# Summing edge rows by source: a sort and plain gathers in place of adding scatters

## The chip, the cores and the metric

The kernel runs on one core of a Trainium2 chip. The metric is the device time of one execution in microseconds (us). TensorE (PE in the profile; PEld is its weight load), VectorE (DVE), ScalarE (ACT), GpSimd (POOL) and SyncE (SP) each run their own instruction stream and meet at semaphores. GpSimd issues the indirect DMAs (one row of DRAM per partition, 128 rows in an instruction); SyncE and ScalarE issue the plain ones.

## The reference, cut to what matters

6250 nodes of 256 channels, 100000 edges (given in the order of `dst`), 128 attributes per edge. Of the two layers, these parts bear on the change:

```
# layer 0: two convolutions over the edges, in each
agg = segment_sum(edge_weight[:, None] * h[src], dst)   # sorted by dst
# layer 1
out_deg = segment_sum(ones, src)
edge_proj = edge_attr @ W_sum + b_sum
sum3d = segment_sum(edge_proj, src)                     # not sorted by src
```

The kernel sums the 128 attributes by `src` first and applies `W_sum` to the sums. Layer 0 also has a mixing stage and 8 sparse experts, layer 1 a mix over the graph and an FFN with attention over a second, larger edge list, which has a sort of its own.

## The kernel before

**Stages in order, with the tags by which the trace shows them.** `set_up` (chunk tables from `dst`); `in` (norm, first weights, 49 tiles of 128 nodes in fours of tiles, `over_fours`); `a1` (`aggregate`: first segment sum by `dst`); `n1` (`dense_and_norms`); `rc` (`rows_from_channels`); `a2` (second `aggregate`); a short `prefix`; `n2`; `mg` (`mix_and_gate_stage`); `dp` (`dispatch`); `e` (`sparse_experts`, 56 groups of tokens); `pc` (`pairs_and_channels`); then stages that the change leaves alone. Each stage is a block: all engines leave one before they enter the next.

**The edge sums, class `EdgeSums`, run beside these stages.** The 100000 edges are 784 chunks of 128, in 98 groups of `B = 8` chunks. For a group SyncE loads the chunk's source numbers, copied to all partitions, and the edge rows (`load`, 512 KB each). VectorE compares every pair of edges in a chunk (`make_equal`, L535); TensorE multiplies that 128x128 matrix with the edge rows (`sum_half`, L562), so that each edge's row holds the sum of all edges of the chunk with its source; ScalarE copies the banks out (`evict_half`, L572); VectorE lets only the first of equal edges keep its node's row (`choose_rows`, L544 to L550); and GpSimd adds the 128 rows into one of four DRAM tables `sums_d` with an indirect DMA that adds (`scatter`, L590):

```
nc.gpsimd.indirect_dma_start(self.out_d[q], bass.IndirectOffsetOnAxis(
    ap=self.row_i[n % 4][:, j:j + 1], axis=0), self.total[n % 4][:, j, 0:P + 1], None,
    compute_op=ALU.add).then_inc(self.landed[q], 16)
```

A table takes its next scatter only when its last has landed. The tables have a column 129 of ones, which gives `out_deg`. They are cleared by 24 DMAs of ScalarE in `set_up` and `in` (`EdgeOrder.clear`). Groups by stage: 1 in `set_up`, 24 in `in`, 6 in `n1`, 9 in `rc`, 6 in `n2`, 22 in `mg`, 3 in `dp`, 27 in `e`; none in `a1` and `a2`. GpSimd runs some two groups behind the others. In `pc` the four tables are loaded again (28 DMAs of 451.5 KB), TensorE adds them (`fold`, L2830, 4 matmuls for each of 49 tiles of 128 nodes; the trace shows each f32 matmul as two rows, here 392), VectorE adds the counts (L2900), and GpSimd gathers the experts' output rows (`pc_y`, L2787, 98 DMAs).

**`aggregate`** walks over 832 chunks of `dst`-sorted edges in 64 windows of `K = 13` steps. GpSimd gathers the step's 128 source rows (L694), at most 14 steps (`LEAD`) ahead of TensorE; VectorE makes a weighted pick matrix 8 steps ahead (`make_pick`, L707); TensorE multiplies (L741) into one of 7 banks; VectorE adds the bank to `acc` (L720) at a column that it loads into registers, 13 at a window's start. ScalarE and TensorE count destination degrees beside that (`CountBeside`, L791 to L825).

**`EdgeSort`** is a bitonic sort of 131072 words (128 partitions of 1024) for the edge list of layer 1: one exchange is two instructions of 128x512 (L876, L877); transposes (L883) and two trips through DRAM bring the partitions' bits into reach. `begin` runs the first `EARLY = 97` steps in `dp`, beside GpSimd's scatters of token rows (`y_rows_d`, L2145), `proceed` three more steps per group in `e`.

## Time and profile before

| | |
|---|---|
| median of 3 runs | 6399.2 us (6387.32 to 6408.03) |
| profiled execution | 6411.35 us, its span 6409.6 us |
| TensorE busy | 3983.4 us (62%), mean granted clock 0.77 of full speed |
| VectorE / ScalarE busy | 3147.4 us (49%) / 2383.1 us (37%) |
| GpSimd busy | 4118.4 us (64%) |

Engines overlap, so no share says what a stage is worth; the table of stages below and the waits in each do. Busy time of GpSimd is the time in which it writes an indirect DMA's descriptors, not that of the transfer; between two such instructions there is a gap that the profile calls issue.

### The profile page before, as it was taken

The page shows a single profiled execution, that of the slowest core. Times are in us where ns is not written, and L with a number is a line of the kernel's source. Part 1 is how long each engine was busy: PE and PEld are TensorE (multiplying, and loading weights), DVE is VectorE, ACT ScalarE, POOL GpSimd, SP SyncE. Part 2 cuts the span into 40 slices and gives each one's busy share as a digit, 9 for nine tenths or more (in the row PEclk, how much of TensorE's full clock was granted, in tenths as well). Part 3 has the DMA queues.
Part 4 walks back from the last instruction along what each step waited for, and adds up shares of the span by engine and source line. Part 5 has one row for each costly group of instructions (what it writes and reads, how often), then busy time and mean ns, then how long its engine had stood idle before and what let it go on. Part 6 is the DMA issues. An engine that isn't in the chain of part 4 may idle for free. (4 is left out here: it accounts for less than half of the span.)

```text
span 6409.6 us, 78108 instructions
## 1 busy us (share of the span) xinstructions
PE 3983.4 (62%) x20465; PEld 3349.5 (52%) x20465; DVE 3147.4 (49%) x8275; ACT 2383.1 (37%) x6816; POOL 4118.4 (64%) x3691
## 2 busy tenths in 40 slices
PE   5655555555664555555556507996775776777763
PEld 4545554454453554555545407885654564555552
DVE  5544444444423444444458776634473345535566
ACT  2225555555434555555544303343441111111112
POOL 5876666666686666666678767786675666666523
PEclk7767767767776777777776658998997898888886
DMA  8773232333373233232368756777663111212235
GB/s 243 143 180 100 87 87 87 88 87 88 78 157 81 86 87 88 86 88 86 87 112 169 143 181 125 170 148 192 156 133 83 38 40 46 52 40 51 51 120 173
DMA packets 704453, 695.04 MB, mean 108 GB/s; under 512 B 97760, under 2 KB 625342, under 8 KB 703444
## 3 DMA queue, kind: packets, MB, share of 16 engines
q0 software_dynamic: 248544, 320.79, 25.2%
q1 hardware_dynamic: 440688, 345.82, 17.8%
q10 hardware_dynamic: 14980, 25.87, 1.1%
q8 instruction: 73, 1.20, 0.1%
q14 instruction: 168, 1.38, 0.1%
HBM read 488.14 MB, written 203.98 MB: 108 GB/s over the span
## 5 line engine op out<-in xcount | busy, mean ns | idle before, releaser
L694 POOL DMA_INDIRECT a_msg<-h_d,a_idx x1664 | 1573.4, 946 | 941.2 <-issue 423.6
L741 PE MATMUL a_part<-a_pick,a_msg 128*128 128x128 f32 x6656 | 1325.0, 366 | 1029.0 <-issue 658.2
L741 PEld LDWEIGHTS a_part<-a_pick,a_msg 128*128 128x128 f32 x6656 | 1204.1, 271 | 1151.4 <-issue 1104.8
L590 POOL DMA_INDIRECT sums_d<-ss_total,ss_row_i x784 | 1273.4, 1624 | 414.8 <-issue 257.4
L720 DVE TENSOR_TENSOR acc<-acc,a_part 128x256 f32 x1664 | 700.9, 421 | 1428.0 <-remote 966.1
L3555 POOL DMA_INDIRECT es_edge<-gat_rows_d,el_idx x824 | 802.6, 974 | 481.6 <-issue 220.5
L707 DVE TENSOR_SCALAR a_pick<-ramp,conv_rel,conv_weight 128x128 f32<-128x128 f32 x1680 | 580.6, 346 | 0.2
L2505 ACT ACTIVATE cb_lent<-e_hp,e_b1c 128x256 f32<-128x256 f32 (+1 forms) x400 | 154.6, 469 | 1020.2 <-PE e_hp L2533 439.7
L2545 PE MATMUL e_yp<-cb_lent 128*128 128x256 f32 (+1 forms) x1568 | 412.1, 421 | 56.7 <-ACTq L2507 51.8
L2545 PEld LDWEIGHTS e_yp<-cb_lent 128*128 128x128 f32 (+1 forms) x1568 | 338.3, 217 | 121.9 <-ACTq L2507 54.2
L2533 PE MATMUL e_hp<-cb_lent 128*128 128x256 f32 (+1 forms) x1600 | 372.4, 390 | 19.8 <-issue 19.4
L2533 PEld LDWEIGHTS e_hp<-cb_lent 128*128 128x128 f32 x1600 | 312.1, 200 | 74.1 <-issue 29.7
L791 ACT ACTIVATE a1c_one_lo<-ramp,a1c_digits 128x128 bf16<-128x128 f32 x928 | 278.0, 387 | 133.7 <-remote 129.6
L791 ACT ACTIVATE a2c_one_lo<-ramp,a2c_digits 128x128 bf16<-128x128 f32 x928 | 278.0, 387 | 132.4 <-remote 117.3
L3763 PE MATMUL e_found<-ep_table,ep_one 128*128 128x392 bf16 x600 | 148.9, 362 | 209.4 <-DVE es_edge L3772 109.0
L673 ACT COPY a_idx<-conv_src 128x13 int32 (+1 forms) x132 | 26.6, 203 | 610.9 <-remote 406.6
L2474 DVE TENSOR_TENSOR cb_lent<-e_yp,cb_lent 128x512 f32<-128x512 f32 (+1 forms) x100 | 67.8, 678 | 368.3 <-DMA gm_x<-in_L_gnn_z_out,gm_out_i 219.8
L791 ACT ACTIVATE a2c_one_hi<-ramp,a2c_digits 128x64 bf16<-128x64 f32 x928 | 228.0, 333 | 3.8 <-issue 3.8
L791 ACT ACTIVATE a1c_one_hi<-ramp,a1c_digits 128x64 bf16<-128x64 f32 x928 | 227.8, 333 | 2.4 <-issue 2.4
L2244 PE MATMUL e_hp<-e_xT,e_wu 128*128 128x256 f32 x896 | 205.1, 382 | 3.7 <-ACT e_xT L2281 3.7
L3772 DVE SCALAR_TENSOR_TENSOR es_edge<-ramp,hots,e_found 128x392 f32<-128x392 f32 x164 | 101.6, 619 | 215.4 <-DMA gat_rows_d<-gm_none 135.1
L2254 PE MATMUL e_yp<-e_wd,e_hid 128*128 128x256 f32 x896 | 206.4, 384 | 1.0 <-DVEq L2339 1.0
(542 smaller groups left out, 6870.5 us busy)
## 6 DMA issues: line engine op xcount, KB each, us to landing
ss_key_row<-keys_d SPq DMA_DIRECT2D x98, 512.0 KB
ss_pay<-in_edge_attr SPq DMA_DIRECT2D x97, 512.0 KB
a_msg<-h_d,a_idx POOLq DMA_INDIRECT x1664
experts_d<-cb_lent SPq DMA_DIRECT2D x96, 256.0 KB
cb_lent<-experts_d SPq DMA_DIRECT2D x30, 512.0 KB
y_rows_d<-node_h SPq DMA_DIRECT2D x28, 512.0 KB
e_xs<-y_rows_d SPq DMA_DIRECT2D x56, 256.0 KB
out_rows_d<-e_ys SPq DMA_DIRECT2D x56, 256.0 KB
```

Source lines behind the costliest of these rows:

```text
L590: nc.gpsimd.indirect_dma_start(self.out_d[q], bass.IndirectOffsetOnAxis(ap=self.row_i[n % 4][:, j:j + 1], axis=0), self.total[n % 4][:, j, ...
L694: nc.gpsimd.indirect_dma_start(msg[(h % 2) * K + b][:], None, table, bass.IndirectOffsetOnAxis(ap=idx[h][:, b:b + 1], axis=0)).then_inc(ga ...
L707: nc.vector.tensor_scalar(pick[slot][:], k.ramp[:], rel[:, ds(s, 1)], weight[:, ds(s, 1)], ALU.is_equal, ALU.mult).then_inc(pick_ready, 1)
L720: nc.vector.tensor_tensor(acc[:, :, ds(at[b], P)], acc[:, :, ds(at[b], P)], part[b % BANKS][:, 0:2, :], ALU.add).then_inc(added, 1)
L741: mm = nc.tensor.matmul(part[b % BANKS][:, half, :], msg[(h % 2) * K + b][:, half * P:(half + 1) * P], pick[b][:], start=True, stop=True)
L791: nc.scalar.activation(one[a][:, j, :], self.k.ramp[:, 0:one[a].shape[2]], ACT.Square, bias=digits[:, a, j:j + 1], scale=-1.0)
L2244: mm = nc.tensor.matmul(hp[u][:, j, :], wu[u][:, (ci * H + j) * P:(ci * H + j + 1) * P], xT[u][:, ci, :], start=ci == 0, stop=ci == 1)
L2254: mm = nc.tensor.matmul(yp[:, a, :], hid[u][:, j, a * P:(a + 1) * P], wd[u][:, j * C:(j + 1) * C], start=j == 0, stop=j == H - 1)
L2505: nc.scalar.activation(hid[e % 2][:, j, 0:w], hp[e % 2][:, j, 0:w], ACT.Gelu, bias=b1[:, e * H + j:e * H + j + 1])
L2533: mm = nc.tensor.matmul(hp[e % 2][:, j, 0:w], w1[:, e, ci, j * P:(j + 1) * P], xT[u][:, ci, 0:w], start=ci == 0, stop=ci == 1)
L2545: mm = nc.tensor.matmul(yp[e % 2][0:r, a, :], hid[e % 2][:, j, a * P:a * P + r], w2[:, e, j, :], start=j == 0, stop=j == H - 1)
L3555: nc.gpsimd.indirect_dma_start(self.edge[:, j, :], None, self.table, bass.IndirectOffsetOnAxis(ap=self.idx[:, j:j + 1], axis=0)).then_inc( ...
```

## The change

The sums are taken in another order and by another mechanism.

**A second sort, class `SourceSort`.** Each edge becomes a word of source number and edge number; the steps of an `EdgeSort` put them in order of source. Step 1 runs in `in` and one step in each of phases 0 and 2 of the 12 fours (23 steps), the rest in `a1` at steps 3, 7 and 11 of each window, before the wait for TensorE's sum. There are 172 steps with 153 exchanges and 14 transposes, then 14 that unpack the words into row indices and run starts; with the slots that it lets pass while a trip through DRAM is under way it takes 61 of the 64 windows. There is no group work in `set_up`, `in`, `a1` and `a2`.

**`EdgeSums` in source order.** GpSimd gathers the edges' rows of a chunk by index (`gather`, 784 gathers of 128 rows of 512 bytes, three groups ahead). VectorE makes 8 pick matrices of 128x128 (`make_pick`) that send each edge's row to the first edge of its run; TensorE and ScalarE sum and evict a group in two halves, and SyncE stores the group's 8 chunks with one DMA of 512 KB to `edge_rows_d` (`store`). Groups by stage: 8 in `n1`, 8 in `rc`, 9 in `n2`, 30 in `mg`, 1 in `dp`, 42 in `e`. GpSimd, three ahead, issues 88, 64, 72, 240, 8 and 312 gathers there. Load DMAs, table clears and `choose_rows` are gone.

**In `pc`**, 28 small matmuls add up runs that go on past a chunk's end, 7 scatters with add put those into `edge_rows_d` (`join_chunks`), then 49 gathers fetch each node's row, spread over the turns from tile 16 on, and one matmul per tile turns it. No table is loaded.

**`SourceCount` in `a2`**: source degrees from comparisons on VectorE, two instructions per window whose ramp operand lies in a spare part of a PSUM bank, and 13 bf16 matmuls on TensorE. `prefix` turns them into each node's first row.

**The other sort**: `EARLY` 97 to 76, `proceed` two or three steps, its trips through DRAM later.

```diff
+    def gather(self, pool, first, last):
+
+        for n in range(first, min(last, self.GROUPS)):
+            b = n % self.RING
+            if n >= self.RING:
+                pool.wait_ge(self.summed, 2 * (n - self.RING) + 2)
+                pool.sem_inc(self.turn, 1)
+            for j in range(self.B):
+                self.nc.gpsimd.indirect_dma_start(self.pay[b][:, j, :], None, self.attr, bass.IndirectOffsetOnAxis(
+                    ap=self.edge[:, j, n:n + 1], axis=0)).then_inc(self.pay_in[b][j // 4], 16)
+
+    def make_pick(self, dve, n):
...
+        for half in (0, 1):
+            if n >= 2:
+                dve.wait_ge(self.summed, 2 * (n - 2) + half + 1)
+            for j in range(4 * half, 4 * half + 4):
+                made = self.nc.vector.tensor_scalar(self.pick[n % 2][:, j, :], self.k.ramp[:], self.begins[:, j, n:n + 1],
+                                                    None, ALU.is_equal)
+            made.then_inc(self.picked, 1)
...
+    def store(self, sp, n):
+
+        b = n % self.RING
+        sp.wait_ge(self.evicted, 2 * n + 2)
+        sp.dma_start(self.rows_d[n * self.B * P:(n + 1) * self.B * P, :].rearrange("(b p) f -> p b f", p=P),
+                     self.total[b][:]).then_inc(self.stored[b], 16)
...
-        self.nc.vector.tensor_tensor(self.equal[b % 2][:], self.key_row[b][:],
-                                     self.key[:, ds(n * B, B)].unsqueeze(2).broadcast_to([P, B, P]),
-                                     ALU.is_equal).then_inc(self.equal_made, 1)
...
-            if nth:
-                pool.wait_ge(self.landed[q], 16 * nth)
-            if j == Q - 1 and n:
-                pool.sem_inc(self.spent, 1)
-            if j == 0:
-                pool.wait_ge(self.rows_ready, n + 1)
-                pool.sem_inc(self.turn, 1)
-            nc.gpsimd.indirect_dma_start(self.out_d[q], bass.IndirectOffsetOnAxis(
-                ap=self.row_i[n % 4][:, j:j + 1], axis=0), self.total[n % 4][:, j, 0:P + 1], None,
-                compute_op=ALU.add).then_inc(self.landed[q], 16)
...
+        nc.vector.tensor_scalar(word[:, 0:W], src[:], 17, self.MARK, ALU.logical_shift_left, ALU.bitwise_or)
...
+    def make(self, dve, n, a):
+
+        B, one = self.COLS, self.one[a]
+        w = one.shape[2]
+        if a == 0:
+            dve.wait_ge(self.used, n + 1)
+        self.nc.vector.tensor_tensor(one[:], self.ramp[:, 0:w].unsqueeze(1).broadcast_to([P, B, w]),
+                                     self.digits[a][:, ds(n * B, B)].unsqueeze(2).broadcast_to([P, B, w]),
+                                     ALU.is_equal).then_inc(self.made, 1)
+
+    def batch(self, pe, n, total):
+
+        pe.wait_ge(self.made, n * 2 + 2)
+        for j in range(self.COLS):
+            mm = self.nc.tensor.matmul(total[:, 2 * NHI:3 * NHI], self.one[0][:, j, :], self.one[1][:, j, :], start=False,
+                                       stop=False, skip_group_check=True)
+        mm.then_inc(self.used, 1)
+
...
+    SORT_AT = (3, 7, 11)
+    SPARE = BANKS - 1
...
+                    if not sources:
+                        beside(n, b)
                     dve.wait_ge(summed, s + (1 + 2 * D))
+                    if sources:
+                        beside(n, b)
                     dve.wait_ge(added, s + R)
...
+            def sort_step(n, b):
+                if b not in SORT_AT:
+                    return
+                if waiting[0]:
+                    waiting[0] -= 1
+                    return
+                placed = next(by_source.program, None)
+                if placed is None:
+                    sorted_up.append(n)
+                elif placed:
+                    waiting[0] = len(SORT_AT)
+
+            def count_sources(n, b):
+                if b == SPARE:
+                    for a in (0, 1):
+                        sources.make(dve, n, a)
+
+            waiting, sorted_up, turns = [0], [], 0
+            while by_source and not sorted_up:
+                window(turns, sort_step)
+                turns += 1
+            for n in range(turns, WINDOWS):
...
-    LEAVES = (11, 13, 20, 22)
-    ENDS = 30
+    LEAVES = (21, 23, 32, 34)
+    ENDS = 42
...
+        for _ in range(3 - t % 2):
...
+                if (n, phase) == (0, 0):
+                    order.begin_sort(dve)
+                elif phase % 2 == 0:
+                    next(order.by_source.program)
...
-            sums.scatter(pool, first - 2, first + IN_GROUPS - 2)
...
-EARLY_GROUPS = 1
-IN_GROUPS = 24
-MIX_GROUPS = 22
-DISPATCH_GROUPS = 3
-DENSE_GROUPS = 6
-ROWS_GROUPS = 9
...
+MIX_GROUPS = 30
+DISPATCH_GROUPS = 1
+LEADS = 3
+DENSE_GROUPS = (8, 9)
+ROWS_GROUPS = 8
...
-    EARLY = 97
-    SUMMED_AT = [16, 24, 32]
...
+            def join_chunks():
+                pool.wait_ge(join_made, 2)
+                pool.sem_inc(turn_to, 1)
+                for q in range(Q):
+                    nc.gpsimd.indirect_dma_start(edge_rows_d, bass.IndirectOffsetOnAxis(
+                        ap=last_row_i[:, q:q + 1], axis=0), join[:, q, :], None, compute_op=ALU.add).then_inc(joined, 16)
+
+            def node_rows(first, last):
+                for t in range(first, last):
+                    nc.gpsimd.indirect_dma_start(edges[:, t, :], None, edge_rows_d, bass.IndirectOffsetOnAxis(
+                        ap=at_row_i[:, t:t + 1], axis=0)).then_inc(edge_in[t // 4], 16)
+
...
+                if t == JOINED_AT:
+                    join_chunks()
+                if t == begin:
+                    pool.wait_ge(joined, 16 * Q)
+                    pool.wait_ge(rows_made, 1)
+                if t >= begin:
+                    node_rows((t - begin) * NT // (REAL_T - begin), (t + 1 - begin) * NT // (REAL_T - begin))
...
+            def add_joins():
+                pe.wait_ge(goes_made, 1)
+                for q in range(Q):
+                    for later in range(q, Q):
+                        mm = nc.tensor.matmul(folded[q // 4][0:W7, q % 4, :], goes_on[later][:, q * W7:(q + 1) * W7],
+                                              begin_rows[:, later, :], start=later == q, stop=later == Q - 1)
+                mm.then_inc(join_ready, 1)
+
...
-                    mm = nc.tensor.matmul(folded[t // 4 % 2][:, t % 4, :], part[g % 2][:, q, j, 0:P], k.ident[:],
-                                          start=q == 0, stop=q == Q - 1)
...
+                nc.tensor.matmul(folded[t // 4 % 2][:, t % 4, :], edges[:, t, :], k.ident[:], start=True, stop=True
+                                 ).then_inc(summed, 1)
```

VectorE in the input stage, one of the fours of tiles, before (`ss_` names belong to `EdgeSums`, `in_` to the stage):

```order
L1129 TENSOR_SCALAR in_xn<-in_x,in_st 128x256 x4
L535 TENSOR_TENSOR ss_equal<-ss_key_row,ss_key 128x1024
L1263 TENSOR_REDUCE in_hs<-in_xn 128x8 x4
L1266 TENSOR_SCALAR in_hs<-in_hs 128x8 x4
L1270 TENSOR_TENSOR in_z<-in_xn,in_hs 128x256 x4
L1274 TENSOR_TENSOR in_sq<-in_z 128x256 x4
L1277 TENSOR_REDUCE in_hs<-in_sq 128x8 x4
L544 TENSOR_SCALAR ss_row_f<-ss_key,ss_rest 128x8
L547 SCALAR_TENSOR_TENSOR ss_row_f<-ss_total,ss_bound,ss_row_f 128x8
L550 TENSOR_SCALAR ss_row_i<-ss_row_f,ss_rest 128x8
L1283 TENSOR_SCALAR in_hs<-in_hs 128x8 x4
L1286 RECIPROCAL in_hs<-in_hs 128x8 x4
L1289 TENSOR_TENSOR in_z<-in_z,in_hs 128x256 x4
```

and after (L1003 and L1004 are one exchange of the new sort, its words in the buffers of `ss_total`):

```order
L1250 TENSOR_SCALAR in_xn<-in_x,in_st 128x256 x4
L1379 TENSOR_REDUCE in_hs<-in_xn 128x8 x4
L1382 TENSOR_SCALAR in_hs<-in_hs 128x8 x4
L1386 TENSOR_TENSOR in_z<-in_xn,in_hs 128x256 x4
L1390 TENSOR_TENSOR in_sq<-in_z 128x256 x4
L1393 TENSOR_REDUCE in_hs<-in_sq 128x8 x4
L1003 TENSOR_TENSOR ss_total<-ss_total 128x256x2
L1004 TENSOR_TENSOR ss_total<-ss_total 128x256x2
L1399 TENSOR_SCALAR in_hs<-in_hs 128x8 x4
L1402 RECIPROCAL in_hs<-in_hs 128x8 x4
L1405 TENSOR_TENSOR in_z<-in_z,in_hs 128x256 x4
```

The comparison of a group and the choice of its rows have gone from between the stage's own instructions, and an exchange stands in one of the gaps.

VectorE in `a1`, around the start of a window, before (an ISA row is a wait, TENSOR_LOAD the load of the 13 registers):

```order
L720 ISA
L720 TENSOR_TENSOR acc<-acc,a_part 128x2x128
L707 TENSOR_SCALAR a_pick<-ramp,conv_rel,conv_weight 128x128
L714 TENSOR_LOAD conv_tile_row
L715 ISA x2
L720 ISA
L720 TENSOR_TENSOR acc<-acc,a_part 128x2x128
```

and after, from step 11 of a window to the next window's start:

```order
L1004 TENSOR_TENSOR ss_total<-ss_total 128x32x16
L810 ISA
L810 TENSOR_TENSOR acc<-acc,a_part 128x2x128
L793 TENSOR_SCALAR a_pick<-ramp,conv_rel,conv_weight 128x128
L810 ISA
L810 TENSOR_TENSOR acc<-acc,a_part 128x2x128
L793 TENSOR_SCALAR a_pick<-ramp,conv_rel,conv_weight 128x128
L800 TENSOR_LOAD conv_tile_row
L801 ISA x2
L810 ISA
```

An exchange now stands ahead of the wait for TensorE's sum of step 11; steps 3 and 7 have one too.

GpSimd in `n1` and `rc`, before (L590 is the scatter; branches enter and leave a stage's block):

```order
L1491 UNCONDITIONAL_BRANCH
L590 DMA sums_d<-ss_total,ss_row_i 6400x129 x48
L1454 UNCONDITIONAL_BRANCH
L1613 UNCONDITIONAL_BRANCH
L590 DMA sums_d<-ss_total,ss_row_i 6400x129 x72
L1591 UNCONDITIONAL_BRANCH
```

and after (L458 is the gather of edge rows):

```order
L1586 UNCONDITIONAL_BRANCH
L458 DMA ss_pay<-in_edge_attr,ss_edge 128x128 x88
L1549 UNCONDITIONAL_BRANCH
L1701 UNCONDITIONAL_BRANCH
L458 DMA ss_pay<-in_edge_attr,ss_edge 128x128 x64
L1679 UNCONDITIONAL_BRANCH
```

48 and 72 scatters have become 88 and 64 gathers.

## Rows read from the trace of the kernel before

**Rows 1.** The page: the span.

```profile
span 6409.6 us, 78108 instructions
```

**Rows 2.** Stages: start:end us, length, busy us of each engine, clock, DMA share, GB/s.

```profile
0.00:61.00 61.00, 15.89 (x50) 9.39 (x50) 21.89 (x75) 2.69 (x5) 9.56 (x24) 0.70 0.83 288
61.00:437.00 376.00, 236.15 (x1201) 212.15 (x1201) 214.47 (x759) 86.03 (x293) 301.96 (x184) 0.70 0.77 151
437.00:1705.00 1268.00, 698.63 (x4258) 639.84 (x4258) 546.07 (x1680) 705.69 (x2178) 787.98 (x833) 0.72 0.33 98
1705.00:1808.00 103.00, 61.25 (x208) 36.69 (x208) 48.55 (x137) 51.66 (x74) 76.83 (x49) 0.77 0.58 95
1808.00:1925.00 117.00, 89.80 (x438) 79.03 (x438) 15.83 (x32) 31.27 (x85) 96.69 (x61) 0.88 0.85 172
1925.00:3225.00 1300.00, 703.98 (x4276) 644.16 (x4277) 547.80 (x1686) 708.82 (x2180) 812.70 (x849) 0.71 0.30 86
3225.00:3312.00 87.00, 52.99 (x194) 32.61 (x193) 45.72 (x131) 49.99 (x71) 65.56 (x42) 0.80 0.57 93
3312.00:3660.00 348.00, 214.33 (x1041) 184.37 (x1040) 272.29 (x927) 135.37 (x434) 287.31 (x184) 0.63 0.80 159
3660.00:3865.00 205.00, 14.56 (x53) 11.82 (x53) 151.03 (x261) 4.74 (x14) 119.03 (x106) 0.51 0.49 158
3865.00:4375.00 510.00, 469.46 (x2448) 416.32 (x2448) 267.98 (x423) 186.67 (x445) 405.00 (x240) 0.96 0.73 145
4375.00:4565.00 190.00, 138.17 (x738) 111.36 (x738) 97.68 (x321) 63.33 (x211) 94.94 (x99) 0.88 0.77 223
```

**Rows 3.** Groups of set-up (0 to 61 us): busy, mean ns, idle before, releaser.

```profile
L535 DVE TENSOR_TENSOR ss_equal<-ss_key_row,ss_key 128x1024 f32<-128x1024 f32 x2 | 2.5, 1226 | 26.6 <-DMA ss_key_row<-keys_d 26.6
```

**Rows 4.** Groups of the input stage (61 to 437 us).

```profile
L590 POOL DMA_INDIRECT sums_d<-ss_total,ss_row_i x184 | 302.0, 1641 | 96.1 <-issue 52.0 <-POOLq L275 25.4 <-DVE ss_row_i L550 8.2
...
L562 PE MATMUL in_sums<-ss_pay,ss_equal 128*128 128x130 f32 x384 | 79.3, 373 | 79.7 <-ACT ss_total L572 79.5
...
L572 ACT COPY ss_total<-in_sums 128x260 f32<-128x260 f32 x96 | 33.1, 377 | 212.8 <-POOLq L586 180.6 <-PE in_sums L562 30.2 <-issue 0.5
...
L1126 DVE RECIPROCAL in_st<-in_st 128x1 f32<-128x1 f32 (+1 forms) x49 | 7.1, 164 | 95.6 <-ACT in_st L1006 95.1
```

**Rows 5.** Groups of the first aggregation (437 to 1705 us).

```profile
L694 POOL DMA_INDIRECT a_msg<-h_d,a_idx x832 | 786.6, 945 | 470.9 <-issue 210.8 <-PE a_part L741 172.9 <-remote 80.6
...
L720 DVE TENSOR_TENSOR acc<-acc,a_part 128x256 f32 x832 | 350.4, 421 | 715.2 <-remote 493.4 <-issue 133.8 <-PE a_part L741 87.5
...
L707 DVE TENSOR_SCALAR a_pick<-ramp,conv_rel,conv_weight 128x128 f32<-128x128 f32 x840 | 290.3, 346 | 0.1
```

**Rows 6.** Waits of the same stretch: us in total, times, longest.

```profile
POOL a_msg L694 <- PE a_part L741: 172.9, 114, 3.6
...
DVE acc L720 <- issue: 133.8, 45, 13.8
```

**Rows 7.** Timeline, single instructions: start us, length us; idle before in brackets.

```profile
901.11 0.95 POOL L694 DMA_INDIRECT a_msg<-h_d,a_idx  x1 [0.30 <-issue]
...
923.62 0.42 DVE L720 TENSOR_TENSOR acc<-acc,a_part 128x256 f32 x1 [7.62 <-remote]
...
3499.74 1.56 POOL L590 DMA_INDIRECT sums_d<-ss_total,ss_row_i  x1 [0.30 <-issue]
```

**Rows 8.** Groups of dispatch (3660 to 3865 us), and one line's min/median/max ns.

```profile
L876 DVE TENSOR_TENSOR gs_word<-gs_word 128x512 f32<-128x512 f32 x91 | 63.1, 693 | 39.2 <-issue 34.4
...
L2145 POOL DMA_INDIRECT y_rows_d<-dp_y,assigned x98: 956/1063/1824, 3687.4 to 3821.5; - x98
```

**Rows 9.** Groups of the first experts (3865 to 4375 us).

```profile
L562 PE MATMUL e_sums<-ss_pay,ss_equal 128*128 128x130 f32 x432 | 57.1, 275 | 0.0
```

**Rows 10.** Groups of pairs_and_channels (4375 to 4565 us).

```profile
L2787 POOL DMA_INDIRECT pc_y<-out_rows_d,assigned x98 | 94.8, 968 | 74.1 <-PE pc_bank L2800 43.9 <-issue 24.4 <-POOLq L2159 4.3
...
L2830 PE MATMUL pc_folded<-ident,pc_part 128*128 128x128 f32 x392 | 53.0, 294 | 8.5 <-DMA pc_part<-sums_d 8.5
```

698 lines of the change are left out of this document (366 added, 332 removed).

## The prediction

> **What bounds the kernel now.** I read the table of stages first [rows 2], because the sums move between stages, and a stage is worth what its last engine needs. Then the groups of each stage that loses or gains work, and the waits of the one that gets the sort.
>
> Set-up takes 61 us with VectorE busy 21.9: it waits 26.6 us for the first group's source numbers [rows 3]. The input stage takes 376 us, GpSimd is busy 302 of them with 184 scatters [rows 2, 4]. ScalarE's eviction of the sums waits 180.6 us for GpSimd's queue, and behind it in ScalarE's order stands the root that VectorE's reciprocal waits for, 95.1 us [rows 4]. So the scatters bound this stage through ScalarE. A scatter holds GpSimd 1.56 us and 0.30 to the next, 1.86; a gather of 128 rows 0.95 and 0.30, 1.25 [rows 7]. At 1.86 the 184 scatters of `mg` are 342 of its 348 us [rows 2, 7], so GpSimd bounds `mg` too. The experts are bound by TensorE (469 busy of 510, clock 0.96), dispatch by VectorE's sort, which goes on to 3865 when GpSimd's last token scatter began at 3821.5 [rows 2, 8].
>
> `a1` and `a2` are the question. A window of 13 steps takes 1268/64 = 19.8 us. GpSimd needs 13 x 1.25 = 16.25, and the rest is its pause for TensorE's release of buffers: 172.9 us in 114 waits [rows 6], 2.7 per window. VectorE needs 546/64 = 8.5 us and is idle for 715 us, mostly for a sum that comes late [rows 2, 5]; one such pause is 7.62 us [rows 7]. At the start of a window it also stands 3.0 us (133.8/45) with nothing to wait for but the register load [rows 6].
>
> **The change, part by part**, against the profiled execution of 6411.35 us, whose span is 6409.6 [rows 1].
>
> *Set-up, -30.* The wait of 26.6 goes, with it two comparisons of 1.23 and the eviction behind them [rows 3]. Bounds -25 and -32.
>
> *Input stage, -126.* VectorE becomes its bound. Its 214.5 busy us lose 24 groups x (1.23 for the comparison, and three small ones, which I put at 0.25 each) = 48, and get 23 sort steps of 1.38 (two instructions of 0.69, priced by the other sort's row [rows 8]), some transposes, the words and a digit list, some 15 us: 166 + 32 + 15 = 213. Of its 162 idle us 95 go [rows 4]; of the other 67 I keep a half. That makes 250. TensorE's 236 lose 79 [rows 2, 4] and hide beneath. Bounds: 235 (no idle but 20 us left) and 285 (all 67 stay).
>
> *Sort in `a1`, +40.* 149 of the 172 steps and the 14 unpacking ones run here, some 2.6 per window. A step in dispatch costs 1.38 busy and 0.43 idle (39.2/91) [rows 8], 1.8 in all; in `a1` I take 1.5 without the idle, as other instructions of VectorE stand right behind. VectorE's need per window is then 8.5 + 3.0 + 3 x 1.5 = 16.0 us, just under GpSimd's 16.25. The steps stand before the wait for the sum, so where VectorE waits anyway they cost nothing; but it waits in pauses, and between them it catches up, and there a step delays `acc`, the bank, TensorE, and with it GpSimd's release. From below the cost is 0 (all in the 11 us that it is idle per window), from above 149 x 1.8 = 268 (all in the catching up). I take +0.6 us per window, nearer the lower end because idle time is more than twice the cost.
>
> *Counts in `a2`, +20.* Per window two comparisons of 1664 and 832 elements, bounded by the comparison of 1024 that takes 1.23 [rows 3]: 2.0 + 1.0 = 3.0 us at that rate, and 13 small matmuls of TensorE, which is busy 11 of 20.3 us per window [rows 2]. VectorE's need is 8.5 + 3.0 + 3.0 = 14.5, further from GpSimd's 16.25 than in `a1`. Bounds 0 and 64 x 3.0 = 190.
>
> *`n1` +11, `n2` +7.* GpSimd issues 88 and 72 gathers: 110 and 90 us at 1.25, with 0.4 for each group's wait 114 and 94, against 103 and 87 [rows 2, 7]. Bounds 0 and +20 together with a wait for the ring of three groups.
>
> *`rc`, -20.* Its 61 scatters in the window become 64 gathers, 80 us, and GpSimd (96.7 busy of 117) is no bound any more; TensorE's 90 us is next, at 88 with one group less [rows 2]. I take 97. Bounds 90 and 117.
>
> *`mg`, -18.* 240 gathers need 300 us and 30 group waits 12; VectorE's 272 busy us lose 22 x 2.0 and get 30 x 8 small ones of at most 0.35 (the weighted pick's price [rows 5]) and I take 0.24, so 286, in a chain with ScalarE and TensorE that leaves it some 45 us idle: 330. Bounds 315 and 350.
>
> *Dispatch, -36.* 21 steps less at 1.8 is 38, and GpSimd's tail (3821.5 and 1.3 us) would bound at -42 [rows 8].
>
> *First experts, +10.* TensorE has 15 groups more: 57.1/27 = 2.1 us each [rows 9], +32. The scatters' tail behind the last matmul goes; TensorE's idle time of 41 us in 510 [rows 2] bounds what that can give, and I take -25. Sort steps at two or three instead of three per group +3. 312 gathers are 390 us of GpSimd, hidden. Bounds -10 and +35.
>
> *`pc`, +23.* The fold loses three quarters of 53.0 us of TensorE [rows 10], which is off the path; GpSimd gets 49 gathers and 7 scatters beside its 98: 98 x 1.27 + 49 x 1.25 + 7 x 1.86 = 199, and a wait for the joins to land, against 190 for the stage now. I take 213. Bounds 190 and 225. `prefix` +1.
>
> The sum: -30 -126 +40 +20 +11 +7 -20 -18 -36 +10 +23 +1 = -118, so 6293 against 6411.35. The profiled execution is 12 us above the median, so 6281 in the median's terms.
>
> **The Trainium skill on the sort beside gathers.** The rows show token scatters beside the sort in dispatch at 1.06 us in the median, the shortest 0.96, the longest 1.82 [rows 8]; so something of an exchange reaches GpSimd, 0.11 us mostly and 0.87 at worst. The Trainium skill, page "SBUF — State Buffer", section "SBUF: two separate sides", says that an operation of VectorE with two SBUF inputs takes a port pair that it shares with GpSimd, for the whole instruction, and that the loser is blocked, as in a descriptor write of 620 ns that took 3100. By that rule an exchange in `a1` would hold up a gather and a count in `a2` with its ramp in PSUM would not; the rows put a mild form of it in the sum's place.
>
> **The rivals.**
>
> *B, all hidden (0.20).* VectorE's idle 11 us per window [rows 2, 5] take sort and counts whole: -118 - 60 = -178, 6221. For it: the steps stand ahead of the wait. Against it: VectorE's idle time lies in long pauses, not before each step.
>
> *C, VectorE becomes the bound of both aggregates (0.20).* This is the slower end. Its pauses are not its to use: a step taken in the catching up lengthens the run, TensorE waits for banks, GpSimd for buffers, and the pause comes again after. The full price is 268 + 190 against the gain of 178 elsewhere: +280, 6679; a half of it gives +51, 6450. It decides from 178/458 = 39% of the full price, about 1.4 us per window of either aggregate. Against it: GpSimd's own rate has to be exceeded first.
>
> *D, the exchange blocks GpSimd (0.08).* GpSimd bounds `a1`, and some 135 exchanges there each hold up one gather by 0.11 to 0.87 us [rows 8]: 15 to 117 us on the forecast, 6296 to 6398. This is the page's rule above. Most of it would still be faster.
>
> *E, the change of mechanism gives little (0.09).* The input stage stays at 285, `rc` and `mg` keep their lengths since data or TensorE bound them (DMA share 0.85 and 0.80 [rows 2]), `pc` takes 225: 35 + 20 + 18 + 12 less gain leave -33, and with +20 more in the aggregates -13: 6386, which this measurement can't tell from no change (it tells about 0.3%, 19 us).
>
> **How the numbers follow.** Forecast A 0.43, its own range 6225 to 6345 by its bounds taken two or three at a time. Faster: A, B and most of D, 0.70. Same: E and the edges of D, 0.10. Slower: C, 0.20. The range of 8 in 10 leaves out the low half of B and the upper two thirds of C: 6190 to 6480.
>
> **What would show it.** Right: set-up about 31 us; an input stage of about 250 us with no GpSimd and VectorE's wait for the root nearly gone; gathers of edge rows at 1.25 us in `n1` and `mg`; `a1` windows of 20 to 21 us with GpSimd still issuing at 1.25 inside a burst. Wrong: `a1` above 1400 us with GpSimd waiting for TensorE more than 173 us by much (C); gathers in `a1` at over 1.0 us busy (D); `mg` at 348 or a long wait for `joined` in `pc` (E).

## The result, and the profile after

The changed kernel takes 6622.1 us (median of 8 executions, 6603.9 to 6628.1) against 6399.1 us (8 executions, 6382.0 to 6408.0): a ratio of 1.0347, interval 1.0332 to 1.0362. It is slower by 3.5%, and the forecast was 6281, with a range of 6190 to 6480. The profiled execution took 6596.27 us; it is 185 us above the profiled one of before.

The table of stages after, in the columns of [rows 2] (set-up, `in`, `a1`, `n1`, `rc`, `a2`, `n2`, `mg`, dispatch, `e`, `pc`; `a2`'s row and its neighbours hold the prefix too):

```profile
span 6594.5 us, 80107 instructions
```

```profile
0.00:36.30 36.30, 11.46 (x34) 5.58 (x34) 14.38 (x57) 0.00 (x0) 10.49 (x25) 0.87 0.45 123
36.30:270.80 234.50, 170.53 (x817) 153.11 (x817) 202.91 (x739) 72.04 (x209) 0.00 (x0) 0.75 0.19 60
270.80:1542.60 1271.80, 740.84 (x4258) 656.46 (x4258) 743.86 (x1989) 707.40 (x2178) 832.31 (x836) 0.70 0.34 102
1542.60:1677.20 134.60, 65.95 (x240) 40.83 (x240) 53.61 (x184) 52.03 (x66) 80.30 (x85) 0.73 0.28 76
1677.20:1792.00 114.80, 87.55 (x422) 75.18 (x422) 12.05 (x56) 26.21 (x65) 60.60 (x64) 0.87 0.44 130
1792.00:3084.70 1292.70, 722.61 (x5099) 653.48 (x5099) 718.33 (x1814) 707.62 (x2178) 787.15 (x832) 0.72 0.29 85
3084.70:3215.90 131.20, 68.74 (x256) 44.20 (x256) 52.94 (x184) 52.80 (x68) 68.34 (x72) 0.71 0.26 72
3215.90:3713.90 498.00, 252.68 (x1166) 225.13 (x1166) 289.73 (x1094) 138.97 (x405) 230.04 (x240) 0.63 0.35 103
3713.90:3882.00 168.10, 5.82 (x21) 4.30 (x21) 114.67 (x204) 1.36 (x3) 113.94 (x106) 0.51 0.52 177
3882.00:4488.60 606.60, 526.35 (x2688) 457.40 (x2688) 308.01 (x677) 193.09 (x421) 318.06 (x312) 0.94 0.43 127
4488.60:4744.00 255.40, 129.77 (x500) 95.10 (x500) 101.91 (x327) 64.16 (x213) 152.99 (x154) 0.71 0.46 132
```

Cut at the first instruction of each stage, in both traces, the lengths change so (the cuts of [rows 2] are rounder, so some stages differ from it by a few us):

| stage | before | after | change | forecast |
|---|---|---|---|---|
| set-up | 60.7 | 36.3 | -24 | -30 |
| `in` | 378.5 | 234.4 | -144 | -126 |
| `a1` | 1269.3 | 1271.9 | +3 | +40 |
| `n1` | 100.9 | 134.6 | +34 | +11 |
| `rc` | 139.1 | 114.8 | -24 | -20 |
| `a2` | 1268.8 | 1292.7 | +24 | +20 |
| `n2` | 96.3 | 131.3 | +35 | +7 |
| `mg` | 355.8 | 498.0 | +142 | -18 |
| dispatch | 198.0 | 168.1 | -30 | -36 |
| `e` | 511.2 | 606.6 | +95 | +10 |
| `pc` | 185.1 | 255.3 | +70 | +23 |
| the rest | 1691.6 | 1696.8 | +5 | +1 |

The four gains came about much as forecast: -24, -144, -24 and -30. The loss stands in the five stages in which edge rows are gathered beside other work: 34 + 35 + 142 + 95 + 70 = 376 us. Nobody there is busy in proportion. In `mg` TensorE is busy 253 of 498 us, VectorE 290, GpSimd 230. Its groups (busy, mean ns of one, idle before, releasers):

```profile
L458 POOL DMA_INDIRECT ss_pay<-in_edge_attr,ss_edge x240 | 230.0, 958 | 268.7 <-PE mg_sums L490 200.0 <-issue 68.7
L490 PE MATMUL mg_sums<-ss_pay,ss_pick 128*128 128x128 f32 x480 | 99.4, 394 | 17.0 <-PEq L1549 17.0
...
L469 DVE TENSOR_SCALAR ss_pick<-ramp,ss_begins 128x128 f32<-128x128 f32 x240 | 52.0, 298 | 43.1 <-PE mg_sums L490 40.7
```

A gather costs 0.96 us, as forecast, and GpSimd waits 200 us for TensorE: it bounds nothing. The waits of the stage, first of before, then of after (us in total, times, longest):

```profile
ACT mg_yT L1869 <- PE mg_turned L1918: 65.1, 23, 3.0
```

```profile
POOL ss_pay L458 <- PE mg_sums L490: 200.0, 25, 13.7
ACT mg_yT L1962 <- DMA a_msg<-h_d,a_idx: 144.3, 31, 12.6
...
PE mg_turned L1995 <- issue: 103.5, 22, 8.3
```

The same instruction, `mg_yT` (ScalarE copies TensorE's transpose of `y` out of PSUM), waited 65 us for TensorE, 3.0 at most; now it waits 144 us, 12.6 at most, and for something that the trace calls `a_msg`, a gather of the aggregation that ended over 130 us before. A releaser that was done long ago is a sign that the name is wrong (the semaphore that ScalarE waits for here told of these gathers' landing in the aggregation, and of TensorE's transposes in `mg`); the single instructions show what happened (start, length, idle before):

```profile
3409.94 0.60 PE L2012 MATMUL mg_turned<-ident,mg_y 128*128 128x128 f32 x4
3410.29 0.94 POOL L458 DMA_INDIRECT ss_pay<-in_edge_attr,ss_edge  x1 [0.30 <-issue]
3411.53 0.94 POOL L458 DMA_INDIRECT ss_pay<-in_edge_attr,ss_edge  x1 [0.30 <-issue]
...
3415.28 0.94 POOL L458 DMA_INDIRECT ss_pay<-in_edge_attr,ss_edge  x1 [0.30 <-issue]
...
3416.53 0.94 POOL L458 DMA_INDIRECT ss_pay<-in_edge_attr,ss_edge  x1 [0.30 <-issue]
...
3415.83 0.76 DVE L1892 TENSOR_TENSOR mg_t<-mg_turned,mg_xn 128x256 f32<-128x256 f32 x2 [6.27 <-remote]
...
3420.03 1.15 ACT L1962 ACTIVATE mg_yT<-mg_turned,mg_beta,mg_gamma 128x128 f32<-128x128 f32 x3 [12.21 <-DMA a_msg<-h_d,a_idx]
```

TensorE's transposes end at 3410.5. ScalarE, which has nothing to do since 3407.8, starts at 3420.0, 9.5 us later. Between lies a row of gathers, one each 1.25 us, whose last ends at 3417.5. VectorE too takes up TensorE's result late, at 3415.8 after an idle time of 6.27 us. The trace also notes when a semaphore is stepped up: the one that `mg_yT` waits for at 3420.00 and 3420.05, the one that VectorE's `mg_t` waits for at 3415.80. So the engines start as soon as the signal is there, and it is the signal that is late. "Remote" in this trace of one core means just this: the semaphore moved, and nobody had ended work then. I counted this in `mg` for the first `mg_yT` of each of the 25 pairs of tiles: the time from the later of TensorE's end and ScalarE's last own work to its start. Before, none of the 25 is over 1 us; after, 20 are, 76 us in sum and 9.7 us at most, and in all 20 the step of the semaphore is noted within 0.1 us of ScalarE's start. This count of **late handoffs** is what the experiments below are read by.

**Only TensorE's signals are late.** Counted over all handoffs of `mg` in this way, those from TensorE to VectorE's `mg_t` are late in 16 of 49 (45 us). Those from ScalarE to TensorE, from VectorE to TensorE and to ScalarE, and from ScalarE to VectorE are over 1 us late in none, though 59 of them fall into a burst of gathers.

**They are the later the longer the burst.** Of the 25 `mg_yT`, 4 come with at most five gathers of an unbroken burst begun, and they are on time. With six begun 4 of 5 are late, with seven all 12 (1.8 to 3.7 us), with eleven all 4 (8.4 to 9.7 us).

In the experts VectorE's `e_ys` shows it as well, with the same false name:

```profile
DVE e_ys L2429 <- DMA a_msg<-h_d,a_idx: 163.3, 19, 15.0
```

There 23 of 56 are late, 123 us in sum; before, none is.

### The profile page after: what moved, and what is told of

It is laid out like the page before. It is cut to its first block and busy times, and to the rows that moved or that the text cites. A ratio compares the mean times of both kernels' runs of the same rounds, so it can differ in the third digit from the quotient of the medians.

```text
span 6594.5 us, 80107 instructions
## 1 busy us (share of the span) xinstructions
PE 4067.3 (62%) x21063; PEld 3386.2 (51%) x21063; DVE 3533.5 (54%) x9177; ACT 2372.7 (36%) x6632; POOL 3706.8 (56%) x3748
## 5 line engine op out<-in xcount | busy, mean ns | idle before, releaser
L777 POOL DMA_INDIRECT a_msg<-h_d,a_idx x1664 | 1616.4, 971 | 1155.0 <-issue 420.1
L857 PEld LDWEIGHTS a_part<-a_pick,a_msg 128*128 128x128 f32 x6656 | 1186.6, 265 | 1027.2 <-issue 972.1
L458 POOL DMA_INDIRECT ss_pay<-in_edge_attr,ss_edge x784 | 768.6, 980 | 746.5 <-issue 221.3
L2338 PE MATMUL e_hp<-e_xT,e_wu 128*128 128x256 f32 x896 | 226.1, 407 | 44.8 <-ACT e_xT L2375 22.6
L469 DVE TENSOR_SCALAR ss_pick<-ramp,ss_begins 128x128 f32<-128x128 f32 x784 | 165.3, 293 | 138.2 <-PE rc_sums L490 59.4
L2338 PEld LDWEIGHTS e_hp<-e_xT,e_wu 128*128 128x128 f32 x896 | 179.3, 206 | 77.8 <-issue 28.3
```

The lines of the kernel that those rows point to most:

```text
L458: self.nc.gpsimd.indirect_dma_start(self.pay[b][:, j, :], None, self.attr, bass.IndirectOffsetOnAxis(ap=self.edge[:, j, n:n + 1], axis=0)) ...
L469: made = self.nc.vector.tensor_scalar(self.pick[n % 2][:, j, :], self.k.ramp[:], self.begins[:, j, n:n + 1], None, ALU.is_equal)
L777: nc.gpsimd.indirect_dma_start(msg[(h % 2) * K + b][:], None, table, bass.IndirectOffsetOnAxis(ap=idx[h][:, b:b + 1], axis=0)).then_inc(ga ...
L857: mm = nc.tensor.matmul(part[b % BANKS][:, half, :], msg[(h % 2) * K + b][:, half * P:(half + 1) * P], pick[b][:], start=True, stop=True)
L2338: mm = nc.tensor.matmul(hp[u][:, j, :], wu[u][:, (ci * H + j) * P:(ci * H + j + 1) * P], xT[u][:, ci, :], start=ci == 0, stop=ci == 1)
```

## The experiments

Every kernel is the changed one with one edit, but for `k20_sortlater`. The kernels ran on several chips, and the kernel before takes 6350 to 6419 us on them (the column "before"): so times are compared by their ratio to it. A single execution has no interval. The stages (us; "late" is the count and sum of late handoffs in `mg`, "distance" the time from one gather's start to the next inside a burst of the edge gathers):

| kernel | executions | time, us | before, us | `n1` | `mg` | `e` | distance | late |
|---|---|---|---|---|---|---|---|---|
| before | 8 | 6399.1 | | 101 | 356 | 511 | 1.86 (adding) | 0 |
| after | 8 | 6622.1 | 6399.1 | 135 | 498 | 607 | 1.25 | 20, 76 us |
| k1_landed | 4 | 6617.3 | 6419.4 | 137 | 498 | 592 | 1.25 | 20, 78 us |
| k2_waits | 4 | 6625.9 | 6419.4 | 142 | 502 | 610 | 1.25 | 20, 81 us |
| k3_plain | 1 | 6299.9 | 6419.4 | 99 | 382 | 504 | none | 0 |
| k4_agg | 4 | 6729.8 | 6419.4 | 136 | 504 | 617 | 1.25 | 20, 77 us |
| k5_scat | 1 | 6598.3 | 6399.0 | 144 | 485 | 597 | 1.27 | 19, 56 us |
| k6_gadd | 1 | 6685.1 | 6399.0 | 168 | 462 | 650 | 1.85 | 0 |
| k7_small | 1 | 6585.1 | 6399.0 | 140 | 484 | 590 | 1.25 | 18, 60 us |
| k8_spaced | 1 | 7870.9 | 6399.0 | 293 | 832 | 1124 | 3.32 | 0 |
| k11_drain | 1 | 7868.7 | 6402.9 | 291 | 830 | 1125 | 3.30 | 0 |
| k12_tiny | 4 | 6619.8 | 6402.9 | 134 | 505 | 636 | 1.27 | 20, 83 us |
| k17_f768 | 1 | 6734.8 | 6399.9 | 172 | 474 | 666 | 1.87 | 0 |
| k16_f512 | 4 | 6571.2 | 6399.9 | 153 | 426 | 612 | 1.66 | 0 |
| k21_f384 | 4 | 6453.3 | 6349.8 | 144 | 403 | 578 | 1.55 | 0 |
| k22_f288 | 1 | 6382.3 | 6349.8 | 138 | 383 | 560 | 1.47 | 0 |

### Is it the number of transfers under way, or the waits of GpSimd?

The scatters of before waited for landings, four under way at most; the gathers run free. **k1_landed** gives the edge gathers the same four lanes:

```diff
             for j in range(self.B):
+                nth = 2 * n + j // 4
+                if nth:
+                    pool.wait_ge(self.landed[j % 4], 16 * nth)
                 self.nc.gpsimd.indirect_dma_start(self.pay[b][:, j, :], None, self.attr, bass.IndirectOffsetOnAxis(
-                    ap=self.edge[:, j, n:n + 1], axis=0)).then_inc(self.pay_in[b][j // 4], 16)
+                    ap=self.edge[:, j, n:n + 1], axis=0)).then_inc(self.landed[j % 4], 16)
```

> The changed kernel, but each gather of edge rows waits until the gather four before it has landed (four counting semaphores in turn, as the scatters of before had), so GpSimd never issues a long burst unchecked. Theory 1, bursts: while gathers follow each other unchecked, signals between the other engines come late (20 waits of ScalarE of over 1.5 us in the mixing stage, none before), and a wait for landing ends that: the mixing stage falls from 498 us to 360 to 400, the first experts from 607 to 520 to 550, in all 6620 to 6400 or 6480. Theory 2, the ring: three buffers of groups are too few, or the gathers are slow to land; then a further wait can only cost: mixing stage 498 or more, in all 6620 or more. Theory 3, the sums' own work on TensorE, VectorE and ScalarE (30 groups where 22 were): no change, 498.

**k2_waits** puts a wait that is already met, and the count behind it, ahead of each gather:

```diff
             for j in range(self.B):
+                if n >= self.RING:
+                    pool.wait_ge(self.summed, 2 * (n - self.RING) + 2)
+                    pool.sem_inc(self.turn, 1)
                 self.nc.gpsimd.indirect_dma_start(self.pay[b][:, j, :], None, self.attr, bass.IndirectOffsetOnAxis(
```

> The changed kernel, but each gather of edge rows is preceded by a wait that is already fulfilled and a semaphore step on GpSimd, where only the first of a group's eight had one. If it is the unbroken run of indirect DMAs in GpSimd's stream that holds the others up, this breaks it and the mixing stage falls as with the wait for landing. If what counts is how many gathers are outstanding, it stays at 490 to 510 us and the whole within 20 us of 6620.

**k4_agg** makes four lanes in the aggregations instead (each gather waits for the one four before it to land, and every 52 steps for all of them):

```diff
+                        at = h * K + b
+                        if at >= 4:
+                            pool.wait_ge(landed[at % 4], i * (16 * K) + 16 * (at // 4))
+                            pool.sem_inc(turn, 1)
                         nc.gpsimd.indirect_dma_start(msg[(h % 2) * K + b][:], None, table, bass.IndirectOffsetOnAxis(
-                            ap=idx[h][:, b:b + 1], axis=0)).then_inc(gathered[h % 2][g], 16)
+                            ap=idx[h][:, b:b + 1], axis=0)).then_inc(landed[at % 4], 16)
```

> The changed kernel, but in both aggregates each gather of node rows waits for the landing of the one four before it, and GpSimd drains its gathers once in 52 steps; the edge sums are as in the changed kernel. By theory 1 the aggregates have the same stalls, before the change too (VectorE waits up to 10 us for sums), and each should fall from 1272 and 1293 us towards GpSimd's 832 x 1.25 = 1040: 1100 to 1200. If the stalls have another cause the waits and drains cost 20 to 60 us per aggregate: 1290 to 1350.

Measured: 1.0303 (1.0272 to 1.0335), 1.0328 (1.0297 to 1.0358) and 1.0480 (1.0460 to 1.0499) times before. The first two keep `mg` at 498 and 502 and all 20 late handoffs; neither the number under way nor more instructions of GpSimd's stream between two gathers matter. So theory 1 as I put it for `k1_landed`, that a wait for the landing ends the lateness, was wrong. Four lanes cost the aggregations 51 and 27 us (`a1` 1323, `a2` 1320), as expected for the case that their pauses have another cause than the number under way.

### Are the gathers the cause at all?

**k3_plain** loads the same number of bytes with plain DMAs of SyncE, so the edge sums are those of other edges; sort, picks, matmuls, evictions and stores stay.

```diff
+        return
+
+    def load(self, sp, n):
...
+        for half in (0, 1):
+            first = (m * self.B + 4 * half) * P
+            sp.dma_start(self.pay[b][:, 4 * half:4 * half + 4, :],
+                         self.attr[first:first + 4 * P, :].rearrange("(b p) f -> p b f", p=P)
+                         ).then_inc(self.pay_in[b][half], 16)
```

> The changed kernel with the indirect gathers of edge rows left out: SyncE loads each group's rows in the order given with two plain DMAs of 256 KB, so the edge sums are those of the wrong edges, and all other work of the sums (picks, matmuls, evictions, stores) stays. Theory 1 or 2 (the gathers are the cost): the mixing stage falls from 498 us to 300 to 350 and the dense stages from 135 to 95 to 105. Theory 3 (the work on the other engines is the cost): the mixing stage stays above 450.

6299.9 us in one execution. `n1` 99, `rc` 85, `n2` 97, `mg` 382, `e` 504: against after 35 + 30 + 34 + 116 + 103 = 318 us less. `mg`'s window and the wait of `mg_yT`, which is TensorE's again and 3.0 us at most:

```profile
3130.00:3511.00 381.00, 233.03 (x1166) 206.09 (x1166) 278.04 (x1094) 137.91 (x405) 0.00 (x0) 0.65 0.47 135
```

```profile
ACT mg_yT L1973 <- PE mg_turned L2023: 71.8, 25, 3.0
```

### Direction, mode or bytes?

Three kernels keep `k3_plain`'s loads, and GpSimd issues at the gathers' places one indirect DMA whose data nobody uses, in four lanes: **k5_scat** a plain scatter of 128 rows to a table in DRAM, **k6_gadd** a gather that adds, **k7_small** a gather of 128 bytes a row instead of 512. So these three too sum other edges.

```diff
-                self.nc.gpsimd.indirect_dma_start(self.pay[b][:, j, :], None, self.attr, bass.IndirectOffsetOnAxis(
-                    ap=self.edge[:, j, n:n + 1], axis=0)).then_inc(self.pay_in[b][j // 4], 16)
+                self.nc.gpsimd.indirect_dma_start(self.trash[j % 4], bass.IndirectOffsetOnAxis(
+                    ap=self.edge[:, j, n:n + 1], axis=0), self.k.ident[:], None).then_inc(self.lanes[j % 4], 16)
...
+                self.nc.gpsimd.indirect_dma_start(self.scratch[j % 4][:], None, self.attr, bass.IndirectOffsetOnAxis(
+                    ap=self.edge[:, j, n:n + 1], axis=0), compute_op=ALU.add).then_inc(self.lanes[j % 4], 16)
...
+                self.nc.gpsimd.indirect_dma_start(self.scratch[j % 4][:], None, self.attr.rearrange("e (a f) -> (e a) f", a=4), bass.IndirectOffsetOnAxis(
+                    ap=self.edge[:, j, n:n + 1], axis=0)).then_inc(self.lanes[j % 4], 16)
```

> The kernel k3_plain (edge rows loaded in plain order, so the edge sums are those of the wrong edges) and in GpSimd's stream, where the changed kernel has its 784 gathers, as many plain scatters of a constant 128x128 tile to unused DRAM tables, at most four under way. Theory 1a, it is gathers that hold the signals of the other engines up: the mixing stage stays near k3_plain's 382 us unless GpSimd's own time bounds it, ScalarE's waits behind TensorE stay below 3 us. Theory 1b, any indirect DMA at 1.25 us apart does it: mixing stage 490 to 500.

> k3_plain, and where the changed kernel has its 784 gathers as many gathers of edge rows into four scratch tiles that add to what is there, at most four under way; nothing reads them. The scatters of before added too and took 1.56 us each. If adding is what makes an indirect DMA harmless to the others, the mixing stage is 380 to 450 us, the latter where 240 x 1.86 bounds it, with no wait of ScalarE behind TensorE above 3 us. If the gather's direction (DRAM to SBUF) is what harms, the waits come back: 490 us or more.

> k3_plain, and where the changed kernel has its 784 gathers as many plain gathers of 128-byte rows instead of 512 into four scratch tiles; nothing reads them. If the bytes or the time on the DMA engines matter, the mixing stage falls to 380 to 420 us; if the instruction on GpSimd matters, which has the same 128 descriptors, it stays at 480 to 500.

The plain scatter brings the late handoffs back (19, 56 us) and so does the gather of a quarter of the bytes (18, 60 us). The adding gather brings none, and `mg_yT` waits for TensorE and 3.0 us at most. First `k5_scat`, then `k6_gadd`, wait and group of GpSimd in `mg`:

```profile
ACT mg_yT L1988 <- DMA a_msg<-h_d,a_idx: 104.5, 28, 10.7
```

```profile
L463 POOL DMA_INDIRECT trash_d<-ident,ss_edge x240 | 237.4, 989 | 250.5 <-PE mg_sums L512 180.0 <-issue 68.1 <-DMA trash_d<-ident,ss_edge 2.4
```

```profile
L465 POOL DMA_INDIRECT ss_scratch<-in_edge_attr,ss_edge x240 | 374.0, 1558 | 89.4 <-issue 71.5 <-PE mg_sums L514 17.5 <-DMA ss_scratch<-in_edge_attr,ss_edge 0.4
```

Not the direction, nor the bytes. What is left is adding itself, or the time that it takes: 1.56 us against 0.99, with the same 0.30 between. `k6_gadd` is slow for another reason, its own time: 240 x 1.86 = 446 of `mg`'s 462 us.

### The distance

**k8_spaced** puts a fill of GpSimd (128x512) and a drain ahead of each gather, **k11_drain** the drain alone, **k12_tiny** three fills of one column.

```diff
             for j in range(self.B):
+                self.nc.gpsimd.memset(self.filler[:], 0.0)
+                pool.drain()
                 self.nc.gpsimd.indirect_dma_start(self.pay[b][:, j, :], None, self.attr, bass.IndirectOffsetOnAxis(
```

> The changed kernel with a fill of a scratch tile and a drain on GpSimd ahead of each gather of edge rows, so that they stand some 2 us apart instead of 1.25 (before, the scatters stood 1.86 apart). If the rate is what harms, the waits of over 3 us go; the mixing stage is then bound by GpSimd's 240 x 2 = 480 us and the dense stages by theirs, so the waits tell it and not the time. If each gather harms by itself, the stage takes more than the changed kernel's 498 us: 520 to 600.

> The changed kernel with only a drain on GpSimd ahead of each gather of edge rows. In k8_spaced fill and drain made the gathers 3.3 us apart, and no handoff from TensorE to ScalarE was late by over 1 us in the mixing stage, where the changed kernel has 20 such of 25. Of the 2.07 us more the fill is 0.54; if the drain is the rest, the gathers stand 2.7 us apart and the stage takes 240 x 2.7 = 650 us without late handoffs; the time is worse. If the drain is cheap, say 0.2 us, this shows whether 1.45 us apart is enough: by the theory of the rate the late handoffs fall to under half.

> The changed kernel with three fills of one column each on GpSimd ahead of each gather of edge rows, some 0.1 us each, so that the gathers stand 1.5 to 1.6 us apart instead of 1.25. Theory of the rate (plain indirect DMAs of 128 rows every 1.25 us are more than what passes them on can take, and signals of other engines wait behind them; at 1.85 us with adding, and at 3.3 us, none does): late handoffs from TensorE to ScalarE in the mixing stage fall from 20 of 25 to under 8, the stage from 498 to 390 to 420 us, the experts from 607 to 520 to 560, the whole from 6620 to 6430 to 6500. Rival, a harm by each gather whatever its distance up to 1.6: 498 us and more, in all 6620 to 6700.

A drain costs about 2 us behind an indirect DMA: the distance is 3.3 us with or without the fill, and `mg` and `e` are GpSimd's (312 x 3.3 = 1030 of 1124). No handoff is late. The tiny fills vanish in the 0.30 us that lie between two gathers anyway, so the distance stays 1.27 and everything stays: 1.0329 (1.0302 to 1.0357), 20 late handoffs. `k12_tiny` in `mg`:

```profile
ACT mg_yT L1966 <- DMA a_msg<-h_d,a_idx: 150.6, 25, 10.0
```

So GpSimd's doing something else between two gathers does not help; time between them may. **k17_f768**, **k16_f512**, **k21_f384** and **k22_f288** put one fill of so many columns ahead of each gather, without a drain:

```diff
             for j in range(self.B):
+                if n or j:
+                    pool.wait_ge(self.filled, n * self.B + j)
+                self.nc.gpsimd.memset(self.filler[:], 0.0).then_inc(self.filled, 1)
                 self.nc.gpsimd.indirect_dma_start(self.pay[b][:, j, :], None, self.attr, bass.IndirectOffsetOnAxis(
```

> As k16_f512 with a fill of 768 columns, the gathers some 1.85 us apart as the scatters of before. Rate theory: no late handoffs, GpSimd bounds the mixing stage at 240 x 1.85 = 444 to 465 us as in k6_gadd. Rival: late handoffs as in the changed kernel, the stage above 500.

> The changed kernel with a fill of 512 columns (0.54 us) on GpSimd ahead of each gather of edge rows, held apart by a semaphore and not by a drain, so that the gathers stand some 1.6 us apart. Rate theory: between 1.27 us (20 of 25 handoffs late) and 1.85 us with adding (none late) lies the point; if 1.6 is past it, late handoffs are under 5 of 25, the mixing stage is 390 to 430 us (240 x 1.6 = 384 from GpSimd), the whole 6450 to 6520. Rival, that only adding or a drain makes them harmless, not the distance: 20 late handoffs, mixing stage 500 or more, 6620 or more.

> As k16_f512 with a fill of 384 columns, the gathers some 1.52 us apart. If late handoffs set in only below this distance: mixing stage 385 to 400 us, dense stages 138 and 126, experts 560, the whole 6450 to 6520. If they set in already: mixing stage above 430.

> As k16_f512 with a fill of 288 columns, the gathers some 1.45 us apart. In the aggregates 1.45 apart gave a mean of 1.54, so I expect some late handoffs here (5 to 15 of 25) and a mixing stage of 400 to 450 us: the edge of what is passed on without delay, between 1.27 and 1.52.

At 1.87, 1.66, 1.55 and 1.47 us no handoff is late, at 1.47 not even behind a hundred gathers in a row, and `mg` takes 474, 426, 403 and 383 us: with plain gathers and their data used. Ratios: 1.0269 (1.0248 to 1.0291) for 512 columns, 1.0156 (1.0135 to 1.0177) for 384; for 288 one execution, 1.005. I had expected 5 to 15 late ones and 400 to 450 us for `mg` at 1.47, and was wrong; the totals of `k16_f512` (6571) and the experts of `k21_f384` (578) came out above their ranges. `mg` under `k22_f288`, its groups on GpSimd, the wait, and single instructions around one handoff:

```profile
3188.00:3570.00 382.00, 202.50 (x1166) 175.18 (x1166) 310.47 (x1094) 138.68 (x405) 319.29 (x480) 0.73 0.45 134
```

```profile
L462 POOL DMA_INDIRECT ss_pay<-in_edge_attr,ss_edge x240 | 231.8, 966 | 40.3 <-issue 40.3
L461 POOL MEMSET ss_filler<- 128x288 f32 x240 | 88.2, 368 | 24.3 <-PE mg_sums L494 24.2
```

```profile
ACT mg_yT L1966 <- issue: 62.1, 22, 3.0
```

```profile
3350.77 0.95 POOL L462 DMA_INDIRECT ss_pay<-in_edge_attr,ss_edge  x1 [0.16 <-issue]
...
3352.27 1.00 POOL L462 DMA_INDIRECT ss_pay<-in_edge_attr,ss_edge  x1 [0.16 <-issue]
...
3352.71 0.79 PE L2016 MATMUL mg_turned<-ident,mg_y 128*128 128x128 f32 x4
...
3353.32 1.51 ACT L1966 ACTIVATE mg_yT<-mg_turned,mg_beta,mg_gamma 128x128 f32<-128x128 f32 x4 [2.91 <-issue]
```

The handoff that took 9.5 us in the kernel after begins here while the four transposes still run, with gathers just before it. 88 us more work for GpSimd make the stage 115 us shorter, to `k3_plain`'s 382. Three ways to set the indirect DMAs apart (a drain, adding, a fill) end the lateness, and three that leave them at 1.25 to 1.27 us (met waits, waits for the landing, tiny fills) do not: the distance is the cause. What holds the signals up is not shown. The other stages show its price. In `n1` GpSimd waited 19.5 us for TensorE in the kernel after; with the fill it waits for nobody and bounds the stage, so the lateness that goes and the fill that comes cancel: 135 and 138 us. In the experts no `e_ys` is late any more (none of 56), but GpSimd's 330 us of gathers, 141 of fills, 51 between and 29 of waiting are 551 of the stage's 560.

### The aggregations

**k13_aggdrain** drains GpSimd ahead of each gather of `aggregate`, and **k18_agg256** fills 256 columns there:

```diff
+                        pool.wait_ge(filled, n * K + (b + 1))
+                        pool.sem_inc(turn, 1)
+                        nc.gpsimd.memset(filler[:], 0.0).then_inc(filled, 1)
                         nc.gpsimd.indirect_dma_start(msg[(h % 2) * K + b][:], None, table, bass.IndirectOffsetOnAxis(
```

> The changed kernel with a drain on GpSimd ahead of each gather of node rows in the two aggregates. At a drain of 0.2 us the gathers stand 1.45 us apart, 832 of them take 1206 us; if the rate is what stalls the aggregates too, each falls from 1272 and 1293 to 1210 to 1240 us. At a drain of 1.5 us each is bound by GpSimd at 832 x 2.7 = 2250 us, and then VectorE's pauses of 5 to 10 us are gone or not: that tells the same.

> The changed kernel with a fill of 256 columns (about 0.3 us) ahead of each gather of node rows in both aggregates, the gathers some 1.4 to 1.5 us apart, 832 of them 1165 to 1250 us. Rate theory, if that is far enough: VectorE's pauses of 5 to 10 us go and the aggregates fall from 1272 and 1293 to 1210 to 1260 us. If it is not: pauses stay and each aggregate takes 1350 to 1500 us.

The drain makes 9941 us of it, `a1` 2954 = 832 x 3.55: that run tells nothing else. With the fill, 1.0367 (1.0343 to 1.0390), `a1` is 1295 and `a2` 1308, 23 and 15 more, between the two ranges that I had expected. VectorE has 10 pauses above 4.5 us ahead of `acc` in `a1`, where the kernels before and after have 61 and 35, and GpSimd waits for TensorE 20 us in place of 169. Now GpSimd bounds the stage, with 832 us of gathers, 279 of fills and 151 between (the 237.8 are its wait through `in`):

```profile
L782 POOL DMA_INDIRECT a_msg<-h_d,a_idx x832 | 831.8, 1000 | 150.6 <-issue 103.4 <-POOL a_filler L781 37.1 <-PE a_part L862 10.1
L781 POOL MEMSET a_filler<- 128x256 f32 x832 | 278.9, 335 | 258.2 <-ACT a_idx L757 237.8 <-PE a_part L862 10.1 <-remote 9.8
```

So the long pauses of `aggregate`, one of them the 7.62 us of [rows 7], fit the same lateness, and were there before the change: 493.4 of the 715.2 us that VectorE was idle ahead of `acc` ended in "remote" [rows 5], the mark seen in `mg`. The prediction read these pauses as a sum that comes late and asked no further. This fill gains nothing all the same: 832 gathers in 1269 us are one each 1.5 us in either kernel, and 1.45 us of distance already costs 1206. A shorter one was not tried.

### `pc`, and the other sort

**k19_pcplain** loads `edge_rows_d` with plain DMAs in place of the 49 gathers, so that `pc` turns other rows.

```diff
+                if m == 9:
+                    sp.wait_ge(joined, 16 * Q)
+                    for f in range(FOURS):
+                        w = min(4, NT - 4 * f)
+                        sp.dma_start(edges[:, 4 * f:4 * f + w, :], edge_rows_d[4 * f * P:(4 * f + w) * P, :].rearrange(
+                            "(b p) f -> p b f", p=P)).then_inc(edge_in[f], 16)
...
-                if t >= begin:
-                    node_rows((t - begin) * NT // (REAL_T - begin), (t + 1 - begin) * NT // (REAL_T - begin))
```

> The changed kernel, but in pairs_and_channels SyncE loads 49 tiles of edge rows in plain order once the joins have landed, in place of GpSimd's 49 gathers of node rows; the edge sums are then not those of the nodes. If the gathers are what makes the stage 255 us long instead of 185, it falls to 190 to 210. If the joins, the late start of the fold or SyncE are the cause it stays above 240.

`pc` goes from 255 to 202 us (one execution, 6559.6 in all):

```profile
4507.00:4709.00 202.00, 126.40 (x500) 93.73 (x500) 102.34 (x328) 63.07 (x213) 106.02 (x105) 0.78 0.58 167
```

The 49 gathers cost 53 us there, 1.08 each; the other 17 of the 70 stay, for the joins and the rest.

**k20_sortlater** is the kernel before with the other sort's schedule of the change alone:

```diff
-    LEAVES = (11, 13, 20, 22)
-    ENDS = 30
+    LEAVES = (21, 23, 32, 34)
+    ENDS = 42
...
-        for _ in range(3):
+        for _ in range(3 - t % 2):
...
-    EARLY = 97
+    EARLY = 76
```

> The kernel before, with only the change's new schedule for the other sort: 76 steps instead of 97 in dispatch, two or three per group in the experts, its trips through DRAM later. In the changed kernel dispatch is 30 us shorter (168 for 198). If the 21 steps hide beside TensorE in the experts, this takes 6370 to 6380; if VectorE, 268 us busy of 510 there, delays TensorE by them, 6395 to 6410. It is the one part of the change that could make a version better than both.

6333.9 us (12 executions) against 6349.8 (17): 0.9976, interval 0.9966 to 0.9986. Of the versions that compute what the kernel must, it is the only one that beats both kernels, by 0.24%; that is little, but the interval leaves out 1. The gain of 16 us lies between what I had expected if the steps hide (19 to 29) and if they do not (4 at most). Dispatch takes 168.1 us as in the kernel after, with the edge sums still those of before, and the experts, at 507.2, take the 21 steps without notice:

```profile
3644.40:3812.50 168.10, 14.75 (x53) 12.03 (x53) 118.08 (x208) 4.51 (x13) 119.09 (x106) 0.51 0.60 193
3812.50:4319.70 507.20, 468.23 (x2448) 415.27 (x2448) 293.95 (x459) 187.03 (x445) 409.42 (x240) 0.96 0.73 146
```

The 30 us of the stage table are a comparison of two chips here; the ratio of times, 16 us, is of one chip. What takes the difference was not looked into.

## Why the prediction was wrong, point by point

The forecast was faster by 118 us; it is slower by 185 in the profiled executions. The sign is wrong, and the time lies above the range.

**The step that failed** is the cost of the edge gathers in `n1`, `n2`, `mg`, `e` and `pc`: each was costed as 1.25 us of GpSimd's own time, hidden where GpSimd is not the bound, and nothing for the other engines. GpSimd's time was right (0.96 + 0.30), and in `mg` it even waits 200 us. But bursts of plain indirect DMAs 1.25 us apart delay TensorE's signals to the other engines (20 of 25 in `mg`, up to 9.7 us), and these stages are chains of short handoffs. The five terms missed by +23, +28, +160, +85 and +47 = 343 us. `k3_plain` shows what the gathers cost in the first four (35 + 34 + 116 + 103 = 288), GpSimd's own time in `n1` and `n2` included, and `k22_f288` that in `mg` it is all distance. For `pc` lateness is not shown. Before, the same places held scatters that add, at 1.86 us; "240 gathers of 1.25 for 184 scatters of 1.86" looked like 42 us less for GpSimd and was a step across the point at which lateness begins.

**Part of `mg`'s miss is something else.** Without any gather it takes 382, where I had 330 (bounds 315 to 350) beside the 348 of [rows 2]: the chain of VectorE, ScalarE and TensorE with 30 groups in place of 22 is longer than VectorE's busy time and 45 us. `k3_plain` has VectorE busy 278 of 381, 103 idle. By the stage table that is +27 for the chain and +116 for the gathers.

**`pc`** +70 for +23. I took the 49 gathers as GpSimd's time behind the bound of 199 us; they cost 53 (`k19_pcplain`), and GpSimd is busy only 153 of 255 us, so it is not GpSimd's sum that bounds the stage. How much of it is lateness was not tried apart.

**Set-up and `in`**: -24 and -144, for -30 and -126. VectorE bounds `in` as said, busy 203 (forecast 213), and 32 us of idle time stayed, about the half of 67 that was kept. So the 16 us below the forecast of 250 are mostly busy time that was put too high, and the stage ended at the lower bound of 235. (The upper bound should have been 213 + 67 = 280, not 285.) The steps of the sort cost 0.68 for the 0.69 taken, and the wait for the root, 95.1 us in [rows 4], is

```profile
L1247 DVE RECIPROCAL in_st<-in_st 128x1 f32<-128x1 f32 (+1 forms) x49 | 4.3, 149 | 4.3 <-issue 3.9 <-ACT in_st L1133 0.4
```

**`a1` and `a2`**: +3 and +24, for +40 and +20. Rival B was right of `a1`: the sort is hidden. VectorE's idle time ahead of `acc` fell from 715.2 [rows 5] to 520.2 us, 195, and its busy time rose by 198 (546.07 to 743.86): the steps fit into the pauses one for one. In `a1` after:

```profile
L777 POOL DMA_INDIRECT a_msg<-h_d,a_idx x832 | 829.2, 997 | 664.9 <-ACT a_idx L756 238.9 <-issue 211.9 <-PE a_part L857 169.3
...
L810 DVE TENSOR_TENSOR acc<-acc,a_part 128x256 f32 x832 | 350.5, 421 | 520.2 <-remote 260.9 <-issue 178.5 <-PE a_part L857 79.8
...
L1003 DVE TENSOR_TENSOR ss_total<-ss_total 128x512 f32<-128x512 f32 x130 | 89.1, 685 | 0.2
```

Rival C (VectorE bounds both aggregations) has the right sign and the wrong place: GpSimd's pause for TensorE is 169.3 us against 172.9 [rows 6]. The 238.9 us ahead of `a_msg` are GpSimd's wait through `in`, where it has no work now.

**Rival D**, that the exchange blocks GpSimd: a gather in `a1` is 997 ns on the mean for 945 [rows 5], 43 us of busy time in 832, and the stage is 3 us longer. So there is an effect, of the mild sort seen in [rows 8], and the aggregation doesn't notice it. The gathers that overlap an exchange take 1.11 us on the mean, the others 0.96. In `a2`, beside the counts, a gather takes what it took before:

```profile
L777 POOL DMA_INDIRECT a_msg<-h_d,a_idx x832 | 787.1, 946 | 490.2 <-issue 208.3 <-remote 160.2 <-PE a_part L857 113.3
```

The Trainium skill, page "SBUF — State Buffer", section "SBUF: two separate sides", says that whichever instruction starts first holds the shared port pair to its end and the other fully blocks, for an instruction of VectorE with two SBUF inputs only against one of GpSimd that reads SBUF; its example of 620 and 3100 ns is a whole DMA beside a copy by VectorE, not a descriptor write alone. The trace agrees with it on which of the two disturbs, the exchange (two SBUF inputs, 997 ns) and not the count (one of its inputs in PSUM, 946 ns). The size is small here: 260 exchange instructions of 0.685 us lengthen GpSimd's busy time by 43 us. The loss came the other way, from GpSimd's DMAs on the signals of TensorE.

**`rc`** -24 for -20, and dispatch -30 for -36: near the forecast. `rc` has 30 us of gather cost in it too (84.6 in `k3_plain`), so this term came out right by luck, with a missing cost and a too high remainder.

**`e`** +95 for +10. I had TensorE's 15 more groups at +32 and took 25 off for the tail; without gathers the stage is even 8 us shorter than before (504), so the 103 us of the gathers are more than the miss of 85, and the other terms were 18 too high.

## What to carry to other kernels

Before a plain indirect DMA takes the place of a slower one beside a chain of short handoffs, look at how far apart GpSimd issues them, not only at GpSimd's busy time: at 1.25 us apart TensorE's signals came up to 10 us late, at 1.47 us and more none did. A wait in the trace whose releaser was done long ago, or that ends in "remote" though one core runs, together with a row of indirect DMAs that ends just before it ends, is the mark of it; and the test is cheap, a fill of some 300 columns on GpSimd ahead of each. Put a gather's price on a chain by a stage that has plain gathers and handoffs already, or leave room for it in the range.

## What the runs showed of the hardware

- Plain indirect DMAs of 128 rows, issued 1.25 to 1.27 us apart, delay TensorE's signals to ScalarE and VectorE (20 of 25 `mg_yT` in `mg`, up to 9.7 us), whether they gather or scatter, and with 128 or 512 bytes a row. The signals of ScalarE and VectorE to each other and to TensorE are on time. At 1.47, 1.55, 1.66, 1.87 and 3.3 us apart none of 25 is late. The point lies between 1.27 and 1.47 us; distances between were not tried.
- The lateness grows with the burst: none with up to five gathers begun, 1.8 to 3.7 us with seven, 8.4 to 9.7 with eleven; at 1.47 us none behind over a hundred. That is how a backlog would behave, but no run shows where one is, nor whether TensorE's matmuls end late or only their signals, as the ends of matmuls in a trace are modelled. Bursts of at most five gathers were not tried.
- An indirect DMA that adds holds GpSimd 1.56 us, plain 0.95 to 1.0, for gathers as for scatters (1.558 in `k6_gadd`). That it takes longer is what kept the kernel before clear of the lateness.
- A drain of GpSimd behind an indirect DMA costs about 2 us (distance 3.30 for 1.25); three fills of one column, or waits that are met, cost nothing, as they fit into the 0.30 us between two.

Open: why the signals are late, and whether a distance between 1.27 and 1.47 us, the spacing only where handoffs stand beside the gathers, or bursts of at most five gathers, brings the change below the kernel before. `k22_f288`, one execution 0.5% above before, is the nearest that was tried.
